# An attention and mixture-of-experts block with both ends in a handwritten order and 512-column score and product calls

**Profile.** One profiled execution on the slowest core, in us unless ns is written; L12 is line 12 of the kernel. 1 busy time (PEld: TensorE's weight loads), 2 busy tenths in 40 slices (PEclk: granted clock), 3 DMA queues, 4 the chain that ended last, 5 costly groups with the idle time before them and its releaser, 6 DMA issues.

```text
span 574.2 us, 12353 instructions
## 1 busy us (share of the span) xinstructions
PE 534.2 (93%) x5092; PEld 402.1 (70%) x5092; DVE 363.5 (63%) x645; ACT 225.6 (39%) x331; POOL 366.0 (64%) x266
## 2 busy tenths in 40 slices
PE   2897879999999999999999999999999999989984
PEld 1775657777677777787778867877776777776752
DVE  1444836867877877676768668756856764618535
ACT  2243342452434344543245424451542462471410
POOL 2413756556657676667877679678886976864610
PEclk9958989999999999999999999999999999999997
DMA  9601211112010201010010100100100000000000
GB/s 175 162 18 43 51 38 45 22 30 56 6 42 1 56 7 42 2 38 6 6 38 2 38 5 3 42 1 6 33 6 7 1 1 2 2 6 6 2 5 14
DMA packets 30518, 15.31 MB, mean 27 GB/s; under 512 B 20472, under 2 KB 26368, under 8 KB 30464
## 3 DMA queue, kind: packets, MB, share of 16 engines
q1 hardware_dynamic: 25088, 13.59, 10.2%
q10 hardware_dynamic: 5376, 0.95, 1.2%
HBM read 6.14 MB, written 1.05 MB: 13 GB/s over the span
## 4 chain that ended last, share of the span: by engine, by line
PE 78%; DVE 7%; POOL 2%; issue 2%; ACT 2%; DMA 0%; POOLq 0%; DVEq 0%; ACTq 0%
PE X L507 21%; PE X L482 20%; PE X L476 7%; PE X L532 6%; PE X L676 5%; PE X L721 4%; PE X L618 4%; PE X L660 3%; PE X L638 2%; PE X L540 2%; DVE max_neg L903 1%; DVE oT L1008 1%; PE X L588 1%; POOL we_g L1191 1%; ACT P L770 1%
## 5 line engine op out<-in xcount | busy, mean ns | idle before, releaser
L1174 POOL TENSOR_TENSOR P_sum<-P_sum,P 128x1024 f32<-128x1024 f32 x74 | 176.3, 2382 | 10.6
L770 ACT ACTIVATE P<-X 128x1024 f32<-128x1024 f32 x144 | 146.8, 1022 | 62.3 <-PE X L482 60.7
L900 DVE TENSOR_REDUCE max_part<-X 128x2 f32<-128x1024 f32 (+3 forms) x108 | 126.7, 1184 | 50.7 <-PE X L540 31.0
L482 PE MATMUL X<-qT,kT 64*128 64x256 f32 x1152 | 151.3, 380 | 0.0
L507 PE MATMUL X<-P,v_sb 128*64 128x256 f32 x1120 | 127.7, 382 | 0.0
L482 PEld LDWEIGHTS X<-qT,kT 64*128 64x128 f32 x1152 | 114.1, 189 | 14.1
L507 PEld LDWEIGHTS X<-P,v_sb 128*64 128x64 f32 x1120 | 77.7, 137 | 42.5 <-issue 4.9
L532 PE MATMUL X<-k_r,q_r 64*128 64x512 f32 (+3 forms) x384 | 92.4, 489 | 2.3 <-ACT q_r L818 2.3
L1164 POOL TENSOR_SCALAR_AFFINE_SELECT P<-P 128x1024 f32<-128x1024 f32 x28 | 30.7, 1096 | 94.9 <-ACT P L770 94.9
L832 ACT COPY o_raw<-X 128x512 f32<-128x512 f32 x32 | 18.8, 586 | 167.6 <-PE X L507 167.6
L476 PE MATMUL X<-shift,ones_r 64*128 64x512 f32 x288 | 70.3, 474 | 4.4 <-DVE shift L991 1.6
(11 more groups left out here) (118 smaller groups left out, 556.0 us busy)
## 6 DMA issues: line engine op xcount, KB each, us to landing
qT<-q_cos SPq DMA_DIRECT2D x112, 64.0 KB, 2.0
rows<-sin_k_dram SPq DMA_DIRECT2D x24, 64.0 KB, 2.3
out_dram<-out_sb SPq DMA_DIRECT2D x16, 64.0 KB, 1.6
x_sb<-x_dram SPq DMA_DIRECT2D x2, 384.0 KB, 7.0
rows<-cos_k_dram SPq DMA_DIRECT2D x8, 64.0 KB, 2.3
P<-wq_dram SPq DMA_DIRECT2D x2, 256.0 KB, 4.1
P<-wq_dram ACTq DMA_DIRECT2D x2, 256.0 KB, 7.2
P<-wo_dram SPq DMA_DIRECT2D x1, 512.0 KB, 8.5
```

Of the source, the lines that this page charges most:

```text
L482: last = nc.tensor.matmul(to[:, e * BANK + c * 2 * T:e * BANK + (c + 1) * 2 * T], kT[rows, b, kb * T:(kb + 1) * T], qT[rows, j % 2, b, c, ...
L770: nc.scalar.activation(P[u % RING][:], X[AT["unit", G, i][0]][:], ACT.Exp, scale=SCALE).then_inc(probs, 1)
L900: nc.vector.tensor_reduce(max_part[:, int(c0 > 0), :, i0:i1], chunks, AX.X, ALU.max)\
L1174: nc.gpsimd.tensor_tensor(total, total, P[u % RING][:], ALU.add).then_inc(summed, 1)
```

**Old kernel.**

| what | value |
|---|---|
| time, median of 3 runs | 576.13 us (575.24 to 579.45) |
| the profiled execution's own time | 575.91 us |
| its span | 574.2 us |
| TensorE busy (PE) | 534.2 us, 93% |
| VectorE busy (DVE) | 363.5 us, 63% |
| ScalarE busy (ACT) | 225.6 us, 39% |
| GpSimd busy (POOL) | 366.0 us, 64% |
| TensorE's share of the chain that ended last | 78% |

**Task.**

```python
def _L0_attn_ref(x, Wq, Wkv, Wo):
    q = x @ Wq
    kv = x @ Wkv
    k, v = jnp.split(kv, 2, axis=-1)
    q = q.reshape(b, n, NUM_HEADS, DIM_HEAD).transpose(0, 2, 1, 3)
    ...
    q = apply_rope(pos, q)
    k = apply_rope(pos, k)
    q = q * scale
    sim = jnp.einsum('bhid,bjd->bhij', q, k)
    ...
    sim = sim - jnp.max(sim, axis=-1, keepdims=True)
    attn = jax.nn.softmax(sim, axis=-1)
    out = jnp.einsum('bhij,bjd->bhid', attn, v)
    out = out.transpose(0, 2, 1, 3).reshape(b, n, INNER)
    return out @ Wo
...
def _L0_ffn_ref(x, gate_w, expert_w, expert_b):
    router_logits = jnp.einsum('tl,el->te', xt, gate_w)
    probs = jax.nn.softmax(router_logits.astype(jnp.float32), axis=-1)
    routing_weights, selected = jax.lax.top_k(probs, TOP_K)
    ...
    for e in range(E):
        ye = xt @ expert_w[e].T + expert_b[e]
        out = out + ye * comb[:, e:e + 1]
...
h = _layernorm(x, axis=-1) * (1 + ca) + sa
x = x + ga * _L0_attn_ref(h, L0_attn_Wq, L0_attn_Wkv, L0_attn_Wo)
h = _layernorm(x, axis=-1) * (1 + cb) + sb
x = x + gb * _L0_ffn_ref(h, L0_ffn_gate_w, L0_ffn_expert_w, L0_ffn_expert_b)
```

**Change tried.** The list is written by hand up to group 3 and after the last group. Part 0's maxima are spread one group at a time. The copy of the query weights with its halves exchanged, which was loaded with two transfers of 256 KB, is made by VectorE from the loaded weights. The gates are applied to the projection and expert weights in two stages each, one for a batch. The last projection is in two stages. PSUM buffers of the last stages are named by hand. The scores of a unit are two matmuls of 512 columns for four of 256, and so are the products of a key block. Left out below are lines that pass the new stages' names on.

```diff
+def early_order():
+
+
+    order = [("silu",), ("stats1", 0), ("mod", 0), ("stats1", 1), ("back",), ("norm1", 0), ("norm1T", 0), ("tab", 0),
+             ("q0", 0), ("norm1", 1), ("q0", 1), ("kv", 0), ("cast0", 0), ("q0", 2), ("max", 0, 0), ("norm1T", 1),
+             ("tab", 1), ("turn",), ("mT", 0, 0, 1), ("q0", 3), ("unit", 0, 0), ("cast0", 1), ("kv", 1), ("q", 1, 0),
+             ("rope", 1, 0), ("max", 0, 1), ("cast", 1), ("mT", 0, 1, 2), ("max", 1, 0), ("max", 1, 1), ("unit", 1, 0),
+             ("pv", 0), ("q", 1, 1), ("mT", 1, 0, 2), ("mod", 1), ("unit", 2, 0), ("pv", 1), ("unit", 3, 0), ("stats1", 2),
+             ("norm1", 2), ("gates",), ("rope", 1, 1), ("pv", 2), ("sums", 0, 0, 2), ("norm1T", 2), ("tab", 2), ("cast", 2),
+             ("scale_wo", 0), ("pv", 3), ("rT", 0, 0, 2), ("kv", 2)]
+    order += [("max", 2, m) for m in range(len(max_jobs(2)))]
+    return order + [("mT", 2, 0, 2), ("cast", 3), ("scale_wo", 1), ("wo", 0)]
+
 def program_order():
-    order = [("silu",), ("stats1", 0), ("mod", 0), ("stats1", 1), ("norm1", 0), ("norm1T", 0), ("tab", 0), ("kv", 0),
-             ("q0", 0), ("q0", 1), ("cast0", 0), ("norm1", 1), ("q0", 2), ("q0", 3), ("cast0", 1)]
-    order += [("max", 0, m) for m in range(len(max_jobs(0)))]
-    order += [("norm1T", 1), ("tab", 1), ("mT", 0), ("cast", 1)]
+    order = early_order()
...
-    for p in range(1, PARTS):
+    for p in range(3, PARTS):
         jobs = [("max", p, m) for m in range(len(max_jobs(p)))]
-        where = [2 * p - 2] if p <= 2 else [2 * p - 3, 2 * p - 2]
+        where = [4] if p == 3 else [6, 7] if p == 4 else [2 * p - 3, 2 * p - 2]
         for n, G in enumerate(where):
             mine = jobs[len(jobs) * n // len(where):len(jobs) * (n + 1) // len(where)]
-            most = len(key_blocks(G)) if G >= 4 else len(mine)
+            most = len(key_blocks(G))
             during[G] += mine[:most]
             before[G] += mine[most:]
-        at(after, 2 * p - 2, "mT", p)
-    at(before, 0, "kv", 1)
-    at(before, 0, "q", 1, 0)
-    at(after, 0, "rope", 1, 0)
-    at(before, 1, "q", 1, 1)
-    at(before, 1, "mod", 1)
-    at(after, 1, "rope", 1, 1)
-    at(after, 1, "gates")
-    at(after, 1, "cast", 2)
-    at(after, 2, "cast", 3)
-    at(after, 1, "scale_wo")
-    at(after, 2, "scale_we")
+        at(after, where[-1], "mT", p, 0, 2)
+    at(after, 4, "scale_we", 0)
+    at(after, 5, "scale_we", 1)
...
-    order += [("norm2", 7), ("sums", 15, 1, 2), ("pv_more", 31, 1), ("norm2T", 7), ("pv_more", 31, 2),
-              ("rT", 15, 1, 2), ("pv_more", 31, 3), ("take", 15), ("wo", 15), ("stats2", 8), ("router", 7), ("expert", 6, 1),
-              ("norm2", 8)]
-    order += [("top", 7, k) for k in range(2)] + [("mix", 6, 1, 0, 4)]
-    order += [("top", 7, k) for k in range(2, TOPS)] + [("mix", 6, 1, 4, EXPERTS)]
-    order += [("norm2T", 8), ("combT", 7), ("router", 8), ("bias", 7), ("expert", 7, 0), ("expert", 7, 1)]
+    order += [("norm2", 7), ("sums", 15, 1, 2), ("pv_more", 31, 1), ("norm2T", 7), ("rT", 15, 1, 2), ("pv_more", 31, 2),
+              ("router", 7)]
+    order += [("top", 7, k) for k in range(TOPS)]
+    order += [("pv_more", 31, 3), ("wo", 15), ("combT", 7), ("take", 15), ("wo_more", 15), ("stats2", 8), ("bias", 7),
+              ("expert", 6, 1), ("mix", 6, 1, 0, EXPERTS), ("norm2", 8), ("expert", 7, 0), ("norm2T", 8),
+              ("mix", 7, 0, 0, 4), ("router", 8), ("expert", 7, 1)]
     order += [("top", 8, k) for k in range(4)]
     for k in range(4):
-        order += [("mix", 7, 0, 2 * k, 2 * k + 2), ("top", 8, 4 + k)]
+        order += [("mix", 7, 0, 4 + k, 5 + k), ("top", 8, 4 + k)]
     return order + [("combT", 8), ("bias", 8), ("mix", 7, 1, 0, EXPERTS)]
 
+
+
+
+HOMES = {("sums", 15, 1, 2): 1, ("norm2T", 7): 3, ("rT", 15, 1, 2): 2, ("router", 7): 1, ("wo", 15): 3, ("combT", 7): 1,
+         ("bias", 7): 0, ("expert", 6, 1): 2, ("expert", 7, 0): 1, ("norm2T", 8): 3, ("router", 8): 0, ("expert", 7, 1): 3,
+         ("combT", 8): 0, ("bias", 8): 2}
...
     for stage in ORDER:
         if stage[0] in FILLS:
-            at[stage] = (turn, signals[turn], frees[turn], last[turn])
-            signals[turn] += FILLS[stage[0]]
-            frees[turn] += stage[0] != "unit"
-            last[turn] = stage
-            turn = (turn + 1) % BUFFERS
+            x = turn
+            if stage in HOMES:
+                x = (at["pv", GROUPS - 1][0] + HOMES[stage]) % BUFFERS
+            else:
+                turn = (turn + 1) % BUFFERS
+            at[stage] = (x, signals[x], frees[x], last[x])
+            signals[x] += FILLS[stage[0]]
+            frees[x] += stage[0] != "unit"
+            last[x] = stage
     return at
...
+            sp.dma_start(wmod_sb[:, 2 * DIM:6 * DIM], wmod[:, 2 * DIM:6 * DIM]).then_inc(loaded["mod1"], 16)
@@ -467,7 +482,7 @@
...
-                    wait_taken(pe, ("mT", p))
+                    wait_taken(pe, ("mT", p, g, g + 1) if p == 0 else ("mT", p, 0, 2))
...
@@ -476,13 +491,10 @@
                     nc.tensor.matmul(to[:, e * BANK:(e + 1) * BANK], ones_r[rows, :],
                                      shift[rows, p % 2, 4 * g:4 * g + 4, :].rearrange("p n t -> p (n t)"),
                                      start=True, stop=False)
-                for c in range(2):
-                    for e in range(2):
-                        rows = slice(e * DH, (e + 1) * DH)
-                        last = nc.tensor.matmul(
-                            to[:, e * BANK + c * 2 * T:e * BANK + (c + 1) * 2 * T], kT[rows, b, kb * T:(kb + 1) * T],
-                            qT[rows, j % 2, b, c, 2 * g:2 * g + 2, :].rearrange("p n t -> p (n t)"),
-                            start=False, stop=(c == 1))
+                for e in range(2):
+                    rows = slice(e * DH, (e + 1) * DH)
+                    last = nc.tensor.matmul(to[:, e * BANK:(e + 1) * BANK], kT[rows, b, kb * T:(kb + 1) * T],
+                                            qT[rows, j % 2, b, :, 2 * g:2 * g + 2, :], start=False, stop=True)
                 last.then_inc(scores, 1)
             def pv(G, part=0):
...
-                    for c in range(2):
-                        for e in range(2):
-                            last = nc.tensor.matmul(
-                                to[e * DH:(e + 1) * DH, c * 2 * T:(c + 1) * 2 * T], v_sb[:, b, kb, :],
-                                source[:, e * BANK + c * 2 * T:e * BANK + (c + 1) * 2 * T],
-                                start=(at == 0 and c == 0), stop=(at == len(order) - 1 and c == 1))
+                    for e in range(2):
+                        last = nc.tensor.matmul(to[e * DH:(e + 1) * DH, 0:BANK], v_sb[:, b, kb, :],
+                                                source[:, e * BANK:(e + 1) * BANK],
+                                                start=(at == 0), stop=(at == len(order) - 1))
                     last.then_inc(products, 1)
...
                 elif name == "q0":
 
                     i = stage[1]
+                    if i == 0:
+                        wait_taken(pe, ("norm1T", 0))
                     if i % 2 == 0:
                         pe.wait_ge(loaded[f"wq{i // 2}"], 16)
-                    if i == 0:
-                        pe.wait_ge(loaded["back"], 32)
+                        pe.wait_ge(wq_backward, i // 2 + 1)
...
                 elif name == "mT":
-                    p = stage[1]
+                    _, p, g0, g1 = stage
                     if len(max_jobs(p)) > PAIRS:
                         pe.wait_ge(max_ready, p - 7)
                     else:
-                        wait_taken(pe, ("max", p, len(max_jobs(p)) - 1))
+
+                        wait_taken(pe, ("max", p, g0 if p == 0 else len(max_jobs(p)) - 1))
...
-                elif name == "wo":
+                elif name in ("wo", "wo_more"):
                     p = stage[1]
                     b = p % 2
-                    if p == 0:
-                        pe.wait_ge(wo_scaled, 1)
-                    to, filled = take(stage)
-                    for n in range(PAIRS):
-                        if p < PARTS - 1 and n == 0:
+                    if p < 2:
+                        pe.wait_ge(wo_scaled, p + 1)
+                    last_part = p == PARTS - 1
+                    to, filled = take(stage) if name == "wo" else (X[AT["wo", p][0]], full[AT["wo", p][0]])
+                    halves = range(2) if not last_part else range(1) if name == "wo" else range(1, 2)
+                    for g in halves:
+                        if last_part:
+                            wait_taken(pe, ("rT", p, g, g + 1))
+                        elif g == 0:
                             wait_taken(pe, ("rT", p, 0, 2))
-                        elif p == PARTS - 1 and n % 4 == 0:
-                            wait_taken(pe, ("rT", p, n // 4, n // 4 + 1))
-                        pair = 4 * (n // 4) + 2 * (n % 2) + n // 2 % 2
```

(101 more changed lines are left out.)

1 line of the change is left out of this document (removed).

**Effect.** The kernel now needs 1.4% less time.

| what | before | after |
|---|---|---|
| time, median | 577.26 us (4 runs, 575.24 to 579.45) | 568.95 us (4 runs, 568.90 to 570.57) |
| ratio to before, 95% interval | | 0.9862 (0.9818 to 0.9906) |
| span of the profiled execution | 574.2 us | 567.1 us |
| TensorE's share of the chain that ended last | 78% | 82% |

The kernel is 1.4% faster. The first fence has the stretches of the earlier trace rows in the kernel after, with the same columns.

What follows compares the result with a forecast made beforehand. The tensor engine was taken to bound the kernel wherever the change acts; 576.1 - 1.5 (calls) - 9 (start) - 2.5 (end) = 563.1 us, predicted as 563 us, 8 times in 10 between 550 and 574.

Steps and rivals of the forecast that it cites:

- one term of its sum: Start of the kernel: 9 us of 14.3 us of idle and slow-clock time expected back.
- The wide calls: Score and product matmuls: columns set the price, only seams between calls go; 1.5 us off.
- The feared holding back of the array's other half: Score blocks and product groups: two-pass f32 calls delay the other half, +37 us, about 600; slower by over 1%: 0.13.
- The start: Early gaps between 30 and 80 us: 8.6 us idle plus 5.7 us slow clock; 9 us expected back.
- the order: Start: handwritten order puts score, maximum and projection work into TensorE's gaps; part of the 9 us.
- copies for which VectorE has room: Start: half a megabyte of turned weights' load becomes VectorE copies; part of the 9 us.
- The end: 560 to 574 us, with 7.3 us of idle time; 2.5 us expected back.
- The first batch's routing: End: last tile's first batch is routed while the last products still run; part of the 2.5 us.
- The second reason named: End: the last projection waits half by half; part of the 2.5 us.

Runs made afterwards that it cites:

- extra products at the old end: Kernel before with one extra f32 product of 512 columns, which nothing reads, in each of three TensorE waits near the end; 576.12 us, ratio 0.9986.
- the new start alone: Kernel after with the 256-column calls and the end of before put back; 575.24 us, ratio 0.9965.

**Why the prediction was right, and where it was too large.**

The change made the kernel 1.4% faster (ratio 0.9862, interval 0.9818 to 0.9906; 568.95 us). Between the two profiled executions the span fell by 7.1 us: 3.3 us are won by the products of group 8, 0.7 us from there to the last products, and 3.1 us behind them. The direction was forecast; the forecast of 563 us was 6 us too low, since one term of its sum was too large. That it came true rests on two loads taken off ScalarE, of which the forecast named one, without a price, and the other not at all: with the new order, end and calls but these loads left on ScalarE, the kernel took 576.19 us, as long as before (ratio 1.0004, 0.9983 to 1.0026). To that extent the direction was luck.

**The wide calls: right.** The forecast took 1.5 us off, because columns and not calls set the price. With the calls alone, the products of group 28 came 1.1 us earlier in the trace and a score block stayed at 1.09 us; the time was the same as before (ratio 0.9999, 0.9973 to 1.0024). The feared holding back of the array's other half, 37 us, did not come. The Trainium skill, "TensorEngine Tiling (Array Packing)", Key Properties, says that tiles operate independently and can execute matmuls in parallel. The trace agrees with it: 32 column-sum passes of 128 columns take 1.01 us, where 32 in a row would take 3.4 us, by an estimate of 0.107 us for one (a quarter of a 512-column pass of 0.43 us).

**The start: mis-sized, 9 us forecast, 3.3 us measured.** The forecast counted idle and slow-clock time in fixed slices and took 9 of 14.3 us as won. At the products of group 4 the lead was in fact 9.2 us. But 5.9 us of it were given back by the products of group 8: 2.3 us is TensorE work that the new list only does later, and 3.6 us are new waits, above all 1.6 us for an exponential and 1.5 us for a shift, that is for work of GpSimd, ScalarE and VectorE that was put off too. Taking away one of them (the tenth exponential waits until the expert weights in its buffer are scaled) made that stretch 1.9 us shorter. The step that failed is reading a gain from the slices where the gaps were, without following the list to the place where both kernels have done the same work.

**The main cause at the start was not the one named.** The forecast put the order first, saw the turned weights' load as copies for which VectorE has room, and did not name the load of the later modulation weights, which the diff moves from ScalarE to SyncE. What lasts is that ScalarE no longer issues these loads, 3.11 and 2.90 us of its own time, ahead of its first normalisation: the first transposes begin 4.4 us earlier. With the one load moved to SyncE and all else as before, they began 3.0 us earlier and group 8 came at 125.78 us, as in the whole change (125.80 us), though in time this was not clear of noise (ratio 0.9983, 0.9957 to 1.0008). With both loads moved and the old order the ratio was 0.9941 (0.9916 to 0.9966); with the new order on top of that it was 0.9965 (0.9940 to 0.9990), so the order added nothing that the runs show. By the landmarks it wins 4.7 us up to group 4 and loses 5.9 us from there to group 8. The old order with both loads moved, the wide calls and the new end was not run; an estimate from its landmark at group 8 (126.96 us, in a trace with a lower clock) is that it would be up to 1.2 us behind the whole change, or level with it. The Trainium skill, "Trainium Kernel Development and Optimization", Key Constraints, says that issuing transfers from several engines only saves the sequencer's issue time. The trace agrees that there is such a time, and here it was ScalarE's own: 2.90 us for a load that SyncE issued in 0.59 us.

**The end: right in size.** 2.5 us were forecast; from the last products to the end it is 17.4 us and was 20.5 us (17.0 to 17.4 us in all eight profiles with the new end), and the new end alone gave a ratio of 0.9915 (0.9885 to 0.9944). The first batch's routing is off the chain but for one transpose, as forecast. The second reason named, that the last projection waits half by half, showed no gain: with the projection whole again the stretch from the last products to the next stage was 4.9 us instead of 5.2 us, and the time was the same (ratio to before 0.9870 against 0.9862). A difference not named is the clock: a run of eight expert passes with 512 columns takes 3.70 us with the new end and 5.4 to 6.7 us in profiles with the old one. Before, four of these passes lay on the chain that ended last and took 2.61 us instead of 1.72 us, so at most 0.9 of the 3.1 us is the clock, and the rest is the shorter chain. Where the start or the calls had already been made faster, all eight lay on that chain, and the slow clock of the old end cost more. No run separates the two, since extra products at the old end did not raise its clock.

**What to carry to other kernels.**

Follow two lists to a place where both have done the same work before you call a difference won: a lead read where the gaps were can be work put off. Look at what stands ahead of the first useful instruction in each engine's own stream; transfers that a compute engine issues are part of its work, and in the trace one moved line gave as much at the start as a whole new order. Time a change at one end together with the other end: here the old end gave back part of what was won ahead of it, and the new one did not.

**What the runs showed of the hardware that was not expected.**

- Issuing one load of 256 KB kept ScalarE busy for 2.90 us, and for 3.44 us in the kernel with the new order and the loads put back, each time behind two loads in pieces of 128 bytes. SyncE issued the same load in 0.59 us, and loads of 384 KB in 0.59 us each. So it isn't the size; what makes the issue long stays open.
- With the same list up to group 8, two profiles had a mean granted clock of 1.00 and 0.93 in the first 24.5 us and came to group 8 at 125.80 and 127.22 us (0.4 us of that apart already at the first transposes). A single profile of the start is uncertain by that much.
- In all four kernels that came to the old end 1 to 4 us earlier than before, it took longer (experts 6.1 to 6.7 us for 5.40 us before); with the new start alone, 3.6 us won at group 8 left 2 us in the span.
